# One token shift of 127 + 1 rows issued as 112 + 15 + 1 rows, in a transformer block on 8 cores

### What is the reference?

```python
x = x + _layernorm(attention(_layernorm(x)))          # 16 heads, window 256
x = x + _layernorm(ffn_stack(_layernorm(x)))          # two of the layers below

def shift_token(t):
    t1, t2 = jnp.split(t, 2, axis=-1)
    t2 = jnp.pad(t2, ((0, 0), (1, 0), (0, 0)))[:, :-1]
    return jnp.concatenate([t1, t2], axis=-1)

def _layer(x, wqkv, qs, ksc, wo, lg, lb, w1, b1, w2, b2):
    h = shift_token(x)
    q, k, v = jnp.split(h @ wqkv, 3, axis=-1)         # 8 heads of 64, l2norm, rotary
    o = local_attention(q, k, v)                      # window 512, looks one window back
    x = x + o @ wo
    h = shift_token(x)                                # the shift that is changed
    mu = h.mean(-1, keepdims=True)
    var = h.var(-1, keepdims=True)
    h = (h - mu) / jnp.sqrt(var + 1e-05) * lg + lb
    a, g = jnp.split(h @ w1 + b1, 2, axis=-1)
    h = a * jax.nn.gelu(g, approximate=False)
    return x + h @ w2 + b2
```

### What was edited?

The transfer of 127 rows becomes two, of 112 rows (0 to 111) and of 15 rows (112 to 126); the one of the single row stays. Each transfer adds 16 to the buffer's semaphore, so the count that VectorE waits for is worked out anew.

```diff
@@ -445,7 +445,8 @@
             sp.wait_ge(iV_x, 2 * (l * NT + i + 1))
             if i >= 2:
                 sp.wait_ge(fA_ln, l * NT + i - 1)
-            sp.dma_start(dst[1:128, :], x_sb[0:127, i * D + 512:i * D + 1024]).then_inc(D_h2B[i % 2], 16)
+            for r, z in ((0, 112), (112, 127)):
+                sp.dma_start(dst[r + 1:z + 1, :], x_sb[r:z, i * D + 512:i * D + 1024]).then_inc(D_h2B[i % 2], 16)
             if i:
                 sp.dma_start(dst[0:1, :],
                              x_sb[127:128, (i - 1) * D + 512:(i - 1) * D + 1024]).then_inc(D_h2B[i % 2], 16)
@@ -1523,8 +1524,9 @@
     def shifts(l, i):
-        n = l * (15 if i % 2 == 0 else 16)
-        return n + i + 1
+        if i % 2 == 0:
+            return 23 * l + 2 + 3 * (i // 2)
+        return 24 * l + 3 * (i // 2 + 1)
```

### Where does the old version spend its time?

How to read it: one execution, slowest core, us unless ns; L and a number is a source line. 1 busy time by engine, 2 the same in 40 slices (tenths; PEclk the granted TensorE clock), 3 DMA queues, 4 the chain that set the end, 5 groups by cost and what they waited for, 6 DMA issues and landing times.

```text
span 2086.9 us, 30643 instructions; the slowest of 8 cores (2064.8 to 2086.9 us)
## 1 busy us (share of the span) xinstructions
PE 1781.4 (85%) x10744; PEld 847.0 (41%) x10944; DVE 932.2 (45%) x1689; ACT 857.7 (41%) x1477; POOL 843.6 (40%) x892
## 2 busy tenths in 40 slices
PE   3799999846578778999999999767778899999998
PEld 1355555422234334444444444334434344444443
DVE  1377777625557773222211212657774222223324
ACT  1478888725457663222111101556664121112211
POOL 2667777718967661110000014977771120001100
PEclk9899999968889888999999999988989999999999
DMA  9734454693786876684025441686775774017713
GB/s 174 187 73 92 90 88 89 95 108 82 83 114 99 89 99 102 107 125 59 11 36 71 69 81 30 78 100 108 104 93 104 115 116 69 27 25 152 144 61 101
DMA packets 359155, 190.44 MB, mean 91 GB/s; under 512 B 284204, under 2 KB 333868, under 8 KB 359008
## 3 DMA queue, kind: packets, MB, share of 16 engines
q1 hardware_dynamic: 294656, 99.91, 30.9%
q0 software_dynamic: 64352, 88.56, 25.9%
HBM read 167.40 MB, written 16.78 MB: 88 GB/s over the span
## 4 chain that ended last, share of the span: by engine, by line
PE 62%; DMA 20%; POOL 5%; DVE 4%; ACT 3%; issue 3%; SPq 3%; POOLq 0%; ACTq 0%; DVEq 0%
PE pX L1022 9%; PE pJ L814 9%; PE pJ L1022 6%; DMA h2B<-x_sb 5%; DMA i_pt<-i_p 5%; DMA w1bf<-w1p 4%; DMA o_pt<-o_p 4%; PE pJ L1003 4%; PE pJ L1002 3%; PE pX L1003 3%; PE pS L1003 3%; PE tbf L1003 3%; PE tr L1002 3%; PE pS L1002 3%; PE pX L1002 3%
## 5 line engine op out<-in xcount | busy, mean ns | idle before, releaser
L562 POOL DMA_DIRECT2D w1bf<-w1p x72 | 55.5, 772 | 587.9 <-PE tbf L1003 564.7
L930 PE MATMUL pJ<-i_wqkv,i_xT 128*128 128x512 bf16 x738 | 191.1, 404 | 30.5 <-DVE i_xT L1378 12.1
L1022 PE MATMUL pX<-w2bf,geglu 128*128 128x512 bf16 (+1 forms) x859 | 197.6, 380 | 1.4 <-issue 0.2
L1467 DVE SCALAR_TENSOR_TENSOR geglu<-pX,b1a_sb,gelu 128x512 bf16<-128x512 f32 x88 | 62.0, 746 | 266.1 <-PE pX L1003 266.1
L1210 ACT ACTIVATE gelu<-pJ,b1g_sb 128x512 f32<-128x512 f32 x88 | 55.7, 684 | 291.0 <-PE pJ L1003 291.0
L1210 ACT ACTIVATE gelu<-pS,b1g_sb 128x512 f32<-128x512 f32 (+1 forms) x88 | 55.7, 683 | 241.1 <-PE pS L1003 241.1
L1002 PE MATMUL pJ<-ln2T,w1bf 128*128 128x512 bf16 x336 | 132.3, 394 | 19.0 <-DMA w1bf<-w1p 17.0
L1003 PE MATMUL pJ<-ln2T,w1bf 128*128 128x512 bf16 x352 | 138.5, 393 | 3.6 <-DVE x_sb L1400 2.9
L1003 PE MATMUL pX<-ln2T,w1bf 128*128 128x512 bf16 x352 | 133.4, 379 | 0.7
L1003 PE MATMUL tbf<-ln2T,w1bf 128*128 128x512 bf16 (+1 forms) x352 | 133.4, 379 | 0.6
L1003 PE MATMUL pS<-ln2T,w1bf 128*128 128x512 bf16 (+1 forms) x352 | 133.4, 379 | 0.6
(11 more groups left out here) (176 smaller groups left out, 3840.4 us busy)
## 6 DMA issues: line engine op xcount, KB each, us to landing
w1bf<-w1p POOLq DMA_DIRECT2D x36, 1024.0 KB, 10.4
w2bf<-w POOLq DMA_DIRECT2D x42, 256.0 KB, 11.5
x_scratch<-x_sb POOLq DMA_DIRECT2D x16, 512.0 KB, 4.0
x1b<-x_scratch SPq DMA_DIRECT2D x16, 512.0 KB, 4.8
h2B<-x_sb SPq DMA_DIRECT2D x32, 254.0 KB
out<-x_sb SPq DMA_DIRECT2D x15, 512.0 KB, 2.9
i_wqkv<-wqkv POOLq DMA_DIRECT2D x16, 384.0 KB, 14.2
x_sb<-x POOLq DMA_DIRECT2D x1, 4096.0 KB, 84.1
```

The lines of the kernel that those rows point to most:

```text
L562: pool.dma_start(bass.AP(FB[l].w1[n % 2], j * 512, [[4096, 128], [512, nj], [1, gw]]), bass.AP(dram[f"w1p{l}"].tensor, j * 2 * HID * 128 + ...
L930: last = pe.matmul(ps[:], B.xT[e % 2][:, x:x + 128], B.wqkv[:, o:o + INNER], start=(j == 0), stop=(j == 7))
L1022: last = pe.matmul(ps[:, 0:512], B.gg[0:kw, (ii * NHT + kk) * 128:(ii * NHT + kk) * 128 + 128], B.w2[0:kw, kk * D + n * 512:kk * D + n * 5 ...
L1467: dve.scalar_tensor_tensor(out, HB[ht % 2][2 + half][0:ow, :].rearrange("p (t k) -> p t k", t=4), b1a[l][0:ow, ht:ht + 1], B.gl[half][0:ow ...
```

### How fast was the old version?

| | |
|---|---|
| time, median of 3 runs | 2087.56 us (2083.96 to 2088.21) |
| span of the profiled execution, slowest core | 2086.9 us (all cores 2064.8 to 2086.9) |
| PE busy | 1781.4 us (85%) |
| DVE, ACT, POOL busy | 932.2, 857.7, 843.6 us (45%, 41%, 40%) |
| DMA queue of SyncE (q1) | 294656 packets, 99.91 MB, 30.9% of 16 engines |

### What happened to the run time?

Faster: a run takes 4.8% less time than it did.

| | before | after |
|---|---|---|
| median of the runs made side by side | 2085.76 us | 1985.74 us |
| ratio, 95% interval | | 0.952 (0.9497 to 0.9544) |
| span of the profiled execution, slowest core (core 6 both times) | 2086.9 us | 1984.2 us |

A forecast was written before the change was run, and what follows sets the result against it. The prediction took the attention's chain to be held by the shift and the transposes behind it in SyncE's queue. Ordinary tiles' 42 us and first tiles' 16 us made about 58 us, giving 2030 us, between 2005 and 2062 us.

The forecast's parts named there:

- 127 rows are one engine's work and 112 are shared: In the shift's transfers: 127 rows go through one DMA engine, 112 rows are a load shared by all sixteen.
- the remaining copy lands within about 3 us: In the split shift: both parts land within about 3 us, where 127 rows held the chain for 12.77 us.
- the rival by which 112 rows still go through one engine: In the split shift: landing stays, up to 32 added issues make about 2104 us at worst; chance of slower 0.04.
- the first tile gives 16 us over both layers: In the attention's first tile: 8 us of its iteration's excess of 10 us are recovered, 16 us over two layers.
- The loads of feed forward weights: In the attention's first tile: weights loading at the same time may hold it, leaving about 2045 us; no separate chance given.
- an ordinary tile: In attention, seven tiles per layer: at most about 3.5 us each, about 3 us after costs, 42 us over two layers.
- iterations without a shift stay: In attention: an iteration without a shift lasts 16.54 us, the level used for an ordinary tile's limit; no gain counted there.
- the shifts within the feed forward give nothing, since TensorE sets the pace there: In the feed forward, tiles 8 to 15: splitting their shifts gains nothing, since TensorE sets the pace.
- VectorE's wait at the copy: In the feed forward: VectorE waits for the shifted rows too, but the chain shows matmuls; no gain counted.
- the transposes behind the copy in SyncE's queue hold the chain: In attention: the shift sits between transposes in SyncE's queue; for the first tile those behind it hold the chain 22.43 us.

### Why was the prediction wrong?

The kernel became 4.8% faster (2085.76 to 1985.74 us), where 2030 us, between 2005 and 2062 us, had been forecast. The main cause: a copy of 127 rows is not shared out over the DMA engines, and for the 12.6 us or so until it lands, transfers that need the same place stand still or crawl. TensorE had waited for two of them, the transposed attention weights (80.3 us) and the feed forward's w1 weights (17.0 us); after the change the sum is 2.9 us. Copies of 126 + 1 + 1 rows measured a ratio of 0.9524, copies of 113 + 14 + 1 rows 0.9917, so it is the number of rows, not the splitting or the bytes.

- **That 127 rows are one engine's work and 112 are shared: right.** In the traces the 2 KB packets of the 127 rows went one at a time, one every 0.080 us, at 0.07 of the 16 engines' time; with 112 + 15 rows some 16 of them were under way at once, with 126 + 1 rows mostly up to 14. The trace does not name the engine of a packet, so "one engine" is read from these numbers. The Trainium skill (DMA: Bandwidth & Descriptors, section Why a DMA increments its semaphore by 16 and not by 1) states that a transfer goes over the largest number of engines up to 16 that divides its rows, which is 16 for 112 rows, 15 for 15, 14 for 126, and 1 for the primes 113 and 127. The runs agree: 126 rows as fast as 112, 113 nearly as slow as 127.
- **That the remaining copy lands within about 3 us: right.** The median is 2.6 us for 112 rows and 2.3 us for 15. So the rival by which 112 rows still go through one engine did not come. Its price was also added up wrongly: 32 issues of 0.65 us are 20.8 us and not 16.
- **That the first tile gives 16 us over both layers: right.** Its iterations fell from 26.60 to 18.69 us and from 26.89 to 18.65 us, 16.2 us together. The 8 us an iteration had been chosen and not worked out, so the close hit is partly luck. The loads of feed forward weights, named as what might hold it all the same, did not.
- **That an ordinary tile, one of the seven behind the first in an attention, gives about 3 us, 42 us in all: too small.** The fourteen iterations gave 51.3 us (27.0 and 24.3 us), 3.7 us each. The forecast took the most that an iteration could give, 3.5 us, from a single one, and took 0.5 us off for what remained of the copy and the second issue; in the trace after, iterations with a shift are down to 15.7 to 16.6 us, the level of those without, except the second tile's of about 20.2 us.
- **That iterations without a shift stay: missed for one in each layer.** The iteration behind the fourth tile had itself been held, 18.75 and 18.25 us; it fell to 16.61 and 16.03 us, 4.4 us that the sum lacked. With the stretches at the ends the attentions gave 76.6 us, where 58 us had been forecast.
- **That the shifts within the feed forward give nothing, since TensorE sets the pace there: wrong, and this is the step that failed.** The forecast read from the chain that matmuls filled these stages and left out the w1 waits that the same chain listed with 4%. With the attention's copies alone split, the kernel took 0.9619 of the time and TensorE still waited 17.9 us for w1; with the feed forward's copies alone split, 0.9875, and no wait for w1 is listed. That is 19 to 26 us: 0.0099 x 2086 = 21 us between the attention's split and the full change, and for the feed forward's split alone 0.0125 x 2089 = 26 us by the ratio and 19 us by the medians. VectorE's wait at the copy was rightly called harmless: with that reader taken away the feed forward's stages stayed at 170 and 171 us. The harm came through the engine that the copy shared with the weights' loads: in the trace before, packets of the two alternated one for one while TensorE waited for w1.
- **That the transposes behind the copy in SyncE's queue hold the chain: right as to which transfers, but the queue is not the reason.** They are the ones that count: with the copy's readers taken away, the time did not move (ratio 1.0001), and TensorE waited 85.0 us for transposes. But with the copy issued from ScalarE's queue instead, nothing was gained either (ratio 1.0022, 81.2 us of waits): over the last 6.5 us of one such copy, 68 to 105 packets of the transposes started in each half microsecond, and up to 566 behind it. What they share is not the queue. The Trainium skill (DMA: Bandwidth & Descriptors, section Issuing engines are not separate DMA queues) says that transfers issued from different engines run on the same DMA engines in the end; this run agrees.

What stays open: the feed forwards gained 21.9 us up to the first addition of their output to a tile, where their waits for w1 summed to 17.0 us. 4.4 us of it were lost again in the rest of the span. That rest took 690.7 to 692.8 us in the traces where the feed forward's copies were 112 + 15 or 126 + 1 rows and 687.2 to 688.9 us in the others; why was not isolated.

### What carries over to other kernels?

Count the rows of every DMA: a copy of 127 rows, the natural size of a shift by one, landed in about 12.6 us where 112 rows landed in 2.6 us, and cutting off one row so that 126 remained was enough. Look for its cost not only at its own reader but at every other transfer in flight: here taking the reader's wait away gained nothing, and freeing the transposes and the weight loads gained 100 us. A wait that the chain lists with a few per cent in a stage that "TensorE bounds" is still time: here 19 to 26 us. And the copy, moved to another queue, did not get out of the way of the others.

### What did the runs show of the hardware that was not expected?

The granted clock of TensorE rose with the gain. The windows of 20 us (stretch, length, busy us of PE, PEld, DVE, ACT and POOL with instructions, granted clock, DMA share, GB/s), in layer 1's attention before:

```profile
1390.00:1410.00 20.00, 15.02 (x114) 7.45 (x116) 13.79 (x30) 12.69 (x25) 13.29 (x13) 0.84 0.93 100
```

and after:

```profile
1344.00:1364.00 20.00, 17.50 (x153) 8.56 (x149) 18.48 (x37) 16.41 (x34) 16.82 (x18) 1.00 0.53 116
```

Before, part of such a stretch ran below 2.4 GHz: 0.66 was granted from 1392 to 1396 us, after TensorE had stood 4.53 us until 1390.52 us for transposed weights, and 1.00 again from 1396 us. After, those waits are gone and the stretch holds 1.00 throughout. TensorE's busy time over the whole program did not fall (1781.4 and 1782.9 us), so the traces show the gain as idle time that went. How much of the 100 us the clock gave was not measured apart from the waits.

SyncE itself was held behind the copy. Its issue of the single row, which follows the copy, took 4.2 us in the median before and 0.55 us after.
